# A fused graph network on eight cores: stores in another order, the last unit in tiles and halves, plain float32 instead of split products for the second pair and the last layer

### What does this kernel compute?

```python
def L0(h):                                  # graph layer with two kernels
    z_l, z_g, v = h @ W_lang.T, h @ W_grav.T, h @ W_V.T
    zn = z_l / norm(z_l)
    A_l = relu(zn @ zn.T) * not_eye
    A_g = exp(-dist2(z_g) / (2 * sigma**2)) * not_eye
    K = w_l * row_stochastic(A_l * adj) + (1 - w_l) * row_stochastic(A_g * adj)
    return (K @ v) @ W_O.T

def L12(x, wq, wk, bm):                     # attention layer, used twice
    q, k = wq @ x, wk @ x                   # 512 values each
    att = softmax(leaky_relu(q[None, :] + k[:, None]))
    return relu(adj @ (x @ att.T) + bm[:, None])

def L3(x):                                  # last graph product
    return (adj * adj).T @ x + bias

x = layernorm(x + L0(x))
x = layernorm(x + L12(x, wq1, wk1, bm1))
x = layernorm(x + L12(x, wq2, wk2, bm2))
x = layernorm(x + L3(x))
```

### What does the change do?

1. `X_PARTS` keeps only the four units of pair 0 (both layers), and `L3_PARTS` is empty: the four `Y` products of pair 1 and the two `L3` of pair 0 are plain float32. The `XS` steps of pair 1 and of layer 2 and the split of `a2` (`A2`) leave the lists of ScalarE, VectorE and GpSimd.
2. Stores are issued in the order (0,0), (1,0), (0,1), (1,1), in place of (0,0), (0,1), (1,0), (1,1).
3. In the last unit, (1,1), tile 0 has its statistics from `bn_stats` and is normalised by ScalarE; tile 1 is computed in two column halves, in two PSUM banks, with statistics half by half, and is normalised by VectorE.
4. For the units (0,0), (1,0), (0,1) both tiles of `L3N` are normalised by VectorE, in place of one by VectorE and one by ScalarE.
5. All engines' lists are re-sorted in places.

```diff
-X_PARTS = {(1, 0, 1), (1, 1, 0), (0, 1, 0), (0, 0, 0), (1, 0, 0), (0, 0, 1), (1, 1, 1), (0, 1, 1)}
-L3_PARTS = {(0, 1), (0, 0)}
+X_PARTS = {(0, 0, 0), (0, 0, 1), (0, 1, 0), (0, 1, 1)}
+L3_PARTS = frozenset()
+LAST = (1, 1)
+NORMED_BY_DVE = {(0, 1), (1, 0), (0, 0)}
# PE list, from the second layer of pair 1 on
-    QT.0.1.1 U.0.1.0.1 YA.1.1.0 YB.1.1.0
-    U.0.1.1.0 QK.1.1.0 YA.1.1.1 YB.1.1.1 QK.1.1.1 QT.1.1.0 U.0.1.1.1 QT.1.1.1 DEN.0.1.1 U.1.1.0.0 L3.0.0 DEN.1.1.0
-    U.1.1.0.1 U.1.1.1.0 DEN.1.1.1 U.1.1.1.1 L3.1.0 L3.0.1 L3.1.1
+    U.0.1.0.0 YA.1.1.0 DEN.0.1.0 YB.1.1.0 U.0.1.0.1
+    QT.0.1.1 YA.1.1.1 YB.1.1.1 QK.1.1.0 U.0.1.1.0 QK.1.1.1 QT.1.1.0 U.0.1.1.1 QT.1.1.1 U.1.1.0.0 DEN.0.1.1 DEN.1.1.0
+    U.1.1.0.1 L3.0.0 U.1.1.1.0 DEN.1.1.1 U.1.1.1.1 L3.1.0 L3.0.1 L3.1.1
# VectorE list, its end
-    L3N.0.0 L3.1.0 NRM.1.1.1 L3.0.1 L3.1.1 L3N.0.1 L3N.1.0 L3N.1.1
+    L3N.0.0 L3.1.0 NRM.1.1.1 L3.0.1 L3N.1.0 L3.1.1 L3N.0.1 LB.1.1 LC.1.1 L3N.1.1
# ScalarE list, its end
-    L3.1.0 L3.0.1 L3N.1.0 L3N.0.1 L3.1.1 L3N.1.1
+    L3.1.0 L3.0.1 L3.1.1 L3N.1.1 LR.1.1
# SyncE list, its end
-    ST.0.0 ST.0.1 ST.1.0 ST.1.1
+    ST.0.0 ST.1.0 ST.0.1 ST.1.1
...
# PE, l3: the second tile of the last unit
+                    if mt and (pair, h) == LAST:
+                        pe.wait_ge(yb[1].free, len(yb[1].count.keys))
+                        for m, into, done in zip(HALF, (b, yb[1]), (b.full, last_half)):
+                            for t in range(NT):
+                                mm = pe.matmul(into.t[:, m], a2[:, t, mt * P:(mt + 1) * P], x_after(pair, 1)[:, NT * h + t, m],
+                                               start=t == 0, stop=t == NT - 1)
+                            mm.then_inc(done, 1)
...
# ScalarE: reciprocal deviation of tile 0 (in rstd_of), norm of tile 0 (in l3n), then that of tile 1
+                    act_own.link(act, nc.scalar.activation(log_var[:, pair, s, h, 0:1], mean_var[:, pair, s, h, 0, 1:2], ACT.Ln,
+                                                           bias=eps_col[:, 0:1]))
+                    nc.scalar.activation(rstd[:, pair, s, h, 0:1], log_var[:, pair, s, h, 0:1], ACT.Exp, scale=-0.5).then_inc(rstd_known[s].sem, 1)
...
+            def last_rstd_of(pair, h):
+                act.wait_ge(last_var, 1)
+                act_own.link(act, nc.scalar.activation(log_var[:, pair, 1, h, 1:2], mean_var[:, pair, 1, h, 1, 1:2], ACT.Ln,
+                                                       bias=eps_col[:, 0:1]))
+                nc.scalar.activation(rstd[:, pair, 1, h, 1:2], log_var[:, pair, 1, h, 1:2], ACT.Exp, scale=-0.5).then_inc(last_rstd, 1)
...
# VectorE
+            def l3_last(pair, h):
+                b, t = u_banks(pair, h)[0], x2[pair][:, NT * h, :]
...
+                nc.vector.tensor_tensor(t, b.t[:], bias_bc[:], add).then_inc(b.free, 1)
+                dve.wait_ge(b.free, b.read(pair, ("L3", h)))
+                dve_own.link(dve, nc.vector.bn_stats(stats[:, pair, 1, h, 0, :], t))
+                dve_own.link(dve, nc.vector.bn_aggr(mean_var[:, pair, 1, h, 0, :], stats[:, pair, 1, h, 0, :]))
+                nc.vector.tensor_scalar(neg_mean[:, pair, 1, h, 0:1], mean_var[:, pair, 1, h, 0, 0:1], -1.0, None,
+                                        mult).then_inc(neg_mean_known[1].sem, 1)
+
+            def last_half_a(pair, h):
...
+                nc.vector.tensor_tensor(t[:, HALF[0]], b.t[:, HALF[0]], bias_bc[:, HALF[0]], add).then_inc(b.free, 1)
+                dve.wait_ge(b.free, b.read(pair, ("L3", h)))
+                nc.vector.bn_stats(stats_late[:, 0, :], t[:, HALF[0]]).then_inc(last_stats, 1)
+
+            def last_half_b(pair, h):
...
+                nc.vector.tensor_tensor(t[:, HALF[1]], yb[1].t[:, HALF[1]], bias_bc[:, HALF[1]], add).then_inc(last_stats, 1)
+                dve.wait_ge(last_stats, 2)
+                nc.vector.bn_stats(stats_late[:, 1, :], t[:, HALF[1]]).then_inc(last_stats, 1)
+                dve.wait_ge(last_stats, 3)
+                nc.vector.bn_aggr(mean_var[:, pair, 1, h, 1, :], stats_late[:]).then_inc(last_var, 1)
```

More of the change, by code:

```diff
@@ new lines @@
+    KT.0.1 GL.1.1 LT.1.0 ZG.1.0 ZG.1.1 LT.1.1 RB.1.0 KV.0.0 ZG.1.2 ZG.1.3 GG.1.0 GG.1.1 KV.0.1 YA.0.0.0 HB.1.1
+    RB.1.1 HB.1.0 V.1.0 YB.0.0.0 V.1.1 QK.0.0.0 V.1.2 V.1.3 QT.0.0.0 KT.1.0 YA.0.0.1 YB.0.0.1 KV.1.0 KT.1.1
+    U.0.0.0.0 QK.0.0.1 KV.1.1 DEN.0.0.0 U.0.0.0.1 QT.0.0.1 YA.1.0.0 YB.1.0.0 U.0.0.1.0 QK.1.0.0 U.0.0.1.1 DEN.0.0.1
+    QT.1.0.0 YA.1.0.1 YA.0.1.0 YB.1.0.1 YB.0.1.0 QK.1.0.1 U.1.0.0.0 QT.1.0.1 DEN.1.0.0 QK.0.1.0 U.1.0.0.1 YA.0.1.1
+    YB.0.1.1 U.1.0.1.0 QT.0.1.0 U.1.0.1.1 DEN.1.0.1 QK.0.1.1 U.0.1.0.0 YA.1.1.0 DEN.0.1.0 YB.1.1.0 U.0.1.0.1
@@ L45 @@
[L45 to L48, removed]
+    XA.0.0 WA.0.0 XT.0.0 WL.0.0 WL.0.1 XT.0.1 XT.0.2 WL.0.2 WL.0.3 XT.0.3 WS.0.0 WS.0.1 ZL.0.0 ZL.0.1 WS.0.2 WS.0.3
@@ new lines @@
+    ZL.0.2 WG.0.0 ZL.0.3 WG.0.1 WG.0.2 WG.0.3 WO.0.0 WO.0.1 SM.0.0 WO.0.2 WO.0.3 GE.0.0 ZG.0.0 ZG.0.1 V.0.0 V.0.1
+    V.0.2 V.0.3 XT.1.0 XT.1.1 ZG.0.2 GE.0.1 ZG.0.3 GL.0.1 GL.0.0 GG.0.0 XT.1.2 XT.1.3 HE.0.0 ZL.1.0 GG.0.1 ZL.1.1
+    HE.0.1 ZL.1.2 ZL.1.3 GE.1.0 KT.0.0 GE.1.1 KT.0.1 GL.1.0 ZG.1.0 ZG.1.1 KV.0.0 ZG.1.2 ZG.1.3 KVN.0.0 XS.0.0.0
+    GL.1.1 GG.1.1 GG.1.0 YA.0.0.0 HE.1.1 KV.0.1 HE.1.0 V.1.0 YB.0.0.0 V.1.1 KVN.0.1 XS.0.0.1 V.1.2 QK.0.0.0 TB.0.0.0
+    KT.1.0 YA.0.0.1 YB.0.0.1 V.1.3 KT.1.1 DH.0.0.0 KV.1.0 KVN.1.0 QK.0.0.1 DEN.0.0.0 KV.1.1 TB.0.0.1 YA.1.0.0
@@ new lines @@
+    YB.1.0.0 STA.0.0.0 NRM.0.0.0 XS.0.1.0 DH.0.0.1 KVN.1.1 QK.1.0.0 TB.1.0.0 DEN.0.0.1 YA.1.0.1 YA.0.1.0 YB.1.0.1
+    STA.0.0.1 NRM.0.0.1 DH.1.0.0 QK.1.0.1 YB.0.1.0 XS.0.1.1 TB.1.0.1 DEN.1.0.0 YA.0.1.1 QK.0.1.0 YB.0.1.1 STA.1.0.0
+    NRM.1.0.0 TB.0.1.0 DH.1.0.1 DEN.1.0.1 DH.0.1.0 YA.1.1.0 DEN.0.1.0 QK.0.1.1 STA.1.0.1 YB.1.1.0 NRM.1.0.1 TB.0.1.1
+    YA.1.1.1 YB.1.1.1 QK.1.1.0 TB.1.1.0 QK.1.1.1 STA.0.1.0 DH.0.1.1 NRM.0.1.0 TB.1.1.1 DH.1.1.0 DEN.0.1.1 DEN.1.1.0
+    STA.0.1.1 DH.1.1.1 STA.1.1.0 NRM.1.1.0 DEN.1.1.1 NRM.0.1.1 L3.0.0 STA.1.1.1 NRM.1.1.1 L3.1.0 L3.0.1 L3.1.1
@@ L49 @@
+    L3N.1.1 LR.1.1
     """,
     "DVE": """
[L51 to L54, removed]
@@ L60 @@
-    QM.1.1.1 QK.1.1.1 DL.0.1.1 AV.1.1.0.0 AV.1.1.0.1 RES.0.1.1 STA.0.1.1 DL.1.1.0 AV.1.1.1.0 L3.0.0 AV.1.1.1.1
-    RES.1.1.0 STA.1.1.0 DL.1.1.1 NRM.1.1.0 NRM.0.1.1 RES.1.1.1 STA.1.1.1 L3N.0.0 L3.1.0 NRM.1.1.1 L3.0.1 L3.1.1
-    L3N.0.1 L3N.1.0 L3N.1.1
+    WA.0.0 WL.0.0 WL.0.1 WL.0.2 WL.0.3 WS.0.0 ZL.0.0 WS.0.1 WS.0.2 ZL.0.1 ZL.0.2 WS.0.3 WG.0.0 ZL.0.3 WG.0.1 WO.0.0
+    WG.0.2 WO.0.1 WG.0.3 WO.0.2 SM.0.0 WO.0.3 SM.0.1 ZG.0.0 ZG.0.1 V.0.0 V.0.1 GL.0.0 LT.0.0 V.0.2 V.0.3 ZG.0.2
+    GL.0.1 GG.0.0 ZG.0.3 LT.0.1 RB.0.0 HB.0.0 RB.0.1 GG.0.1 ZL.1.0 EG.0.0 HB.0.1 ZL.1.1 EG.0.1 ZL.1.2 ZL.1.3 KT.0.0
@@ new lines @@
+    KT.0.1 GL.1.0 ZG.1.0 LT.1.0 GL.1.1 LT.1.1 RB.1.0 ZG.1.1 KV.0.0 KVN.0.0 ZG.1.2 ZG.1.3 GG.1.1 GG.1.0 KV.0.1 HB.1.0
+    HB.1.1 RB.1.1 EG.1.1 QM.0.0.0 KVN.0.1 EG.1.0 QK.0.0.0 KT.1.0 AV.0.0.0.0 AV.0.0.0.1 KV.1.0 QM.0.0.1 KT.1.1
+    QK.0.0.1 DL.0.0.0 KV.1.1 KVN.1.0 RES.0.0.0 STA.0.0.0 KVN.1.1 AV.0.0.1.0 AV.0.0.1.1 NRM.0.0.0 QM.1.0.0 QK.1.0.0
+    DL.0.0.1 AV.1.0.0.0 RES.0.0.1 STA.0.0.1 AV.1.0.0.1 QM.1.0.1 QK.1.0.1 NRM.0.0.1 DL.1.0.0 QM.0.1.0 QK.0.1.0
+    AV.1.0.1.0 RES.1.0.0 STA.1.0.0 AV.1.0.1.1 DL.1.0.1 QM.0.1.1 AV.0.1.0.0 AV.0.1.0.1 NRM.1.0.0 RES.1.0.1 DL.0.1.0
@@ L63 @@
+    QK.0.1.1 STA.1.0.1 NRM.1.0.1 RES.0.1.0 QM.1.1.0 STA.0.1.0 AV.0.1.1.0 AV.0.1.1.1 QK.1.1.0 QM.1.1.1 QK.1.1.1
+    AV.1.1.0.0 AV.1.1.0.1 NRM.0.1.0 DL.0.1.1 DL.1.1.0 AV.1.1.1.0 AV.1.1.1.1 RES.0.1.1 STA.0.1.1 RES.1.1.0 STA.1.1.0
+    DL.1.1.1 L3.0.0 NRM.1.1.0 NRM.0.1.1 RES.1.1.1 STA.1.1.1 L3N.0.0 L3.1.0 NRM.1.1.1 L3.0.1 L3N.1.0 L3.1.1 L3N.0.1
+    LB.1.1 LC.1.1 L3N.1.1
     """,
@@ L65 @@
     XA.0.0 XT.0.0 XT.0.1 XT.0.2 XT.0.3 WS.0.0 WS.0.1 WS.0.2 WS.0.3 XT.1.0 XT.1.1 XT.1.2 XT.1.3 XS.0.0.0 XS.0.0.1
-    V.1.0 V.1.1 V.1.2 V.1.3 DS.0.0.0 XS.1.0.0 DS.0.0.1 XS.1.0.1 XS.0.1.0 DS.1.0.0 XS.0.1.1 DS.1.0.1 DS.0.1.0
-    XS.1.1.0 XS.1.1.1 DS.0.1.1 XS.0.2.0 DS.1.1.0 DS.1.1.1 XS.0.2.1
+    V.1.0 V.1.1 V.1.2 V.1.3 DS.0.0.0 DS.0.0.1 XS.0.1.0 DS.1.0.0 XS.0.1.1 DS.1.0.1 DS.0.1.0 DS.0.1.1 DS.1.1.0
+    DS.1.1.1
     """,
@@ L70 @@
     XA.0.0 WA.0.0 XT.0.0 WL.0.0 XT.0.1 WL.0.1 XT.0.2 WL.0.2 XT.0.3 WL.0.3 WS.0.0 WS.0.1 WS.0.2 WS.0.3 SM.0.0 WG.0.0
-    WG.0.1 WG.0.2 WG.0.3 X0.0.0 X0.0.1 XT.1.0 XT.1.1 XT.1.2 XT.1.3 X0.1.0 X0.1.1 BI.0.0 ST.0.0 ST.0.1 ST.1.0 ST.1.1
+    WG.0.1 WG.0.2 WG.0.3 X0.0.0 X0.0.1 XT.1.0 XT.1.1 XT.1.2 XT.1.3 X0.1.0 X0.1.1 BI.0.0 ST.0.0 ST.1.0 ST.0.1 ST.1.1
     """,
@@ L236, in resnorm_kernel @@
         row_sum, sq_sum = sb("row_sum", [P, PAIRS, 2, 2, NT]), sb("sq_sum", [P, PAIRS, 2, 2, NT])
+        stats_late = sb("stats_late", [P, 2, 6])
         squares = sb("squares", [P, NT, D])
@@ L288, in resnorm_kernel @@
         x_loaded = [sem("x_loaded_0"), sem("x_loaded_1")]
+        last_half, last_stats, last_var, last_rstd = sem("last_half"), sem("last_stats"), sem("last_var"), sem("last_rstd")
         stored = [sem("stored_0"), sem("stored_1")]
@@ L456, in store @@
```

(61 more changed lines are left out.)

20 lines of the change are left out of this document (1 added, 19 removed).

### What did one profiled run look like?

The page is one execution under the profiler, slowest core; times in us unless marked ns, Lnnn a source line. Parts: engine busy times, 40 slices in busy tenths (PEclk is TensorE's granted clock), DMA queues, the critical chain, the costliest instruction groups (busy, mean ns, idle before and its releaser), DMA issues.

```text
span 234.7 us, 3399 instructions; the slowest of 8 cores (233.2 to 234.7 us)
## 1 busy us (share of the span) xinstructions
PE 219.4 (93%) x1156; PEld 167.2 (71%) x1156; DVE 160.6 (68%) x379; ACT 133.4 (57%) x305; POOL 80.6 (34%) x65
## 2 busy tenths in 40 slices
PE   7899999999899999999999999999999979999930
PEld 5768899889799999998895674866546565634510
DVE  0355796250857759489649897866888698996840
ACT  3366562222644330557771788686569974389992
POOL 0375300002600000040198339646564485450400
PEclk9999999999999999999999999999999999999985
DMA  3998791000000000000043000000000000000227
GB/s 76 198 296 263 212 271 43 0 1 0 4 0 0 3 0 3 0 1 0 3 93 131 0 3 1 0 0 1 3 1 0 0 0 0 4 0 0 89 80 190
DMA packets 6897, 11.56 MB, mean 49 GB/s; under 512 B 1248, under 2 KB 2400, under 8 KB 6880
## 3 DMA queue, kind: packets, MB, share of 16 engines
q1 hardware_dynamic: 6880, 11.35, 17.1%
HBM read 9.25 MB, written 2.10 MB: 48 GB/s over the span
## 4 chain that ended last, share of the span: by engine, by line
PE 84%; ACT 5%; DMA 4%; DVE 2%; issue 2%; SPq 1%; DVEq 0%; ACTq 0%
PE bank_p L475 26%; PE bank_g L711 12%; PE bank_u L711 12%; DMA att<-in_w_l 4%; PE bank_g L483 3%; PE bank_g L482 3%; PE bank_g L475 2%; PE bank_y L475 2%; PE bank_u L475 2%; PE bank_y L668 2%; PE bank_y L669 2%; PE bank_y L672 2%; PE bank_g L750 2%; PE bank_g L628 1%; ACT squares L873 1%
## 5 line engine op out<-in xcount | busy, mean ns | idle before, releaser
L1275 POOL TENSOR_TENSOR x_l<-x,x_h 128x512 fp32r<-128x512 f32 x12 | 15.8, 1340 | 62.1 <-ACT x_h L951 62.1
L711 PE MATMUL bank_g<-att,y_out_late 128*128 128x512 f32 x64 | 28.8, 593 | 0.1
L711 PE MATMUL bank_u<-att,y_out 128*128 128x512 f32 x64 | 28.7, 592 | 0.0
L1180 DVE TENSOR_SCALAR att<-k_exp,ab 128x512 f32<-128x512 f32 x32 | 22.3, 748 | 8.1 <-ACT k_exp L927 7.7
L828 ACT ACTIVATE z_h<-bank_p 128x512 fp32r<-128x512 f32 x14 | 8.4, 597 | 23.1 <-PE bank_p L475 19.8
L1046 DVE SCALAR_TENSOR_TENSOR z_l<-z_h,bank_p 128x512 fp32r<-128x512 f32 x14 | 9.6, 684 | 16.8 <-ACT z_h L828 16.7
L711 PEld LDWEIGHTS bank_g<-att,y_out_late 128*128 128x128 f32 x64 | 11.8, 189 | 12.6 <-issue 11.0
L711 PEld LDWEIGHTS bank_u<-att,y_out 128*128 128x128 f32 x64 | 11.6, 190 | 12.0 <-issue 11.8
L475 PE MATMUL bank_p<-xt_h,wg_h 128*128 128x256 f32 x64 | 18.2, 284 | 0.0
L475 PE MATMUL bank_p<-xt_h,wg_l 128*128 128x256 f32 x64 | 18.0, 281 | 0.0
L475 PE MATMUL bank_p<-xt_l,wg_h 128*128 128x256 f32 x64 | 18.0, 281 | 0.0
(11 more groups left out here) (245 smaller groups left out, 645.2 us busy)
## 6 DMA issues: line engine op xcount, KB each, us to landing
x<-in_w_o SPq DMA_DIRECT2D x4, 256.0 KB, 6.3
x<-in_w_v SPq DMA_DIRECT2D x4, 256.0 KB, 7.5
wg_stage<-in_w_g SPq DMA_DIRECT2D x4, 256.0 KB, 8.2
x<-in_xn SPq DMA_DIRECT2D x2, 512.0 KB, 6.5
x_late<-in_xn SPq DMA_DIRECT2D x2, 512.0 KB, 5.8
out<-x SPq DMA_DIRECT2D x4, 256.0 KB, 2.8
out<-x_late SPq DMA_DIRECT2D x4, 256.0 KB, 4.0
xt_in<-in_xt SPq DMA_DIRECT2D x3, 256.0 KB, 8.0
```

What stands on the lines that cost most here:

```text
L711: mm = pe.matmul(b.t[:], y_out[pair][:, h, i, y_cols(layer, ot)], att[n][:, i, :], start=i == 0, stop=i == KD - 1)
L1180: nc.vector.tensor_scalar(att[n][:, i, :], k_exp[n][:], ab[:, pair, h, 0, i:i + 1], ab[:, pair, h, 1, i:i + 1], mult, vmax).then_inc(att_v ...
L1275: nc.gpsimd.tensor_tensor(x_l[pair][:, t, :], x_of(pair, layer)[:, t, :], f32(x_h[pair][:, t, :]), ALU.subtract).then_inc(x_lo.sem, 1)
```

### What were the times without the change?

| | before |
|---|---|
| time, median of 3 runs | 237.37 us (237.31 to 237.72) |
| time of the profiled execution | 236.53 us, span of its slowest core 234.7 us |
| spans of the 8 cores | 233.2 to 234.7 us, granted clock 0.985 to 0.992 |
| PE busy | 219.4 us (93%) |
| VectorE, ScalarE, GpSimd busy | 160.6, 133.4, 80.6 us |
| chain that ended last | PE 84%, ScalarE 5%, DMA 4%, VectorE 2% |
| stores, issue to landing | 256 KB each, median 2.8 us (pair 0), 4.0 us (pair 1) |

### What was expected?

The prediction took TensorE to set the pace up to the last matmul (busy 93%). Its terms, 3.2 us of work less 1.3 of waits and 1.1 at the end, gave +0.8 us: 238.1 us, range 236.0 to 239.4 us.

### Faster or slower?

The edit saved 1.4% of the run time.

| | before | after |
|---|---|---|
| time, median of all four runs | 237.34 us | 234.35 us |
| the same without the after kernel's run of 268.55 us | 237.34 us | 233.83 us |
| ratio after / before, 95% interval | | 0.9858 (0.9816 to 0.9901) |
| span of the slowest core | 234.7 us | 232.0 us |
| PE busy | 219.4 us (93%) | 222.2 us (96%) |

A forecast was written before the change was run, and what follows sets the result against it.

The forecast's parts named there:

- Added work: On TensorE: four plain y products add 0.5 us each, two plain last graph products 0.6 us each, 3.2 us in all.
- Waits closed: Around the second pair's last y product: new order and shorter chains close 1.3 us of the 0.47 and 1.50 us waits.
- Work of the other engines: Up to the last matmul: work taken from ScalarE, VectorE and GpSimd was already hidden behind TensorE; no gain counted.
- The chain at the end: Last matmul to last normalised tile, 5.1 us: halves and bn_stats save 0.6 us, with VectorE's unit (0,1) norms falling into it.
- The last store: Last normalised tile to end of span, 4.2 us: less traffic ahead of the last store saves 0.5 us.
- The rival with both waits closed in full and 2.5 us gained at the end: Whole kernel: half tiles about 2 us earlier, 3.2 - 2.0 - 2.5 = -1.3 us, 236.1 us; chance of faster 0.35.

### Why was the forecast wrong?

The forecast said slower by 0.8 us, to 238.1 us: 3.2 us of matmul work added, 1.3 us of waits closed, 1.1 us gained at the end. The kernel became faster, 237.34 to 234.35 us (ratio 0.9858, interval 0.9816 to 0.9901).

**The main cause of the gain is the end of the kernel, above all that the tiles of unit (1,0) are normalised and stored early.** From the last matmul to the end of the span the cores took 5.17 + 4.63 us before and 4.11 + 3.18 us after (medians), 2.5 of the 2.65 us by which the median span fell. Putting the old end back into the changed kernel gave 4.93 + 4.81 us and a ratio of 0.9983 to the kernel before, with an interval that includes 1. Putting back only the store order gave 235.77 us and took the last part from 3.18 to 4.87 us, while TensorE's stretch (99.53 us) and the chain (4.11 us) stayed. The order pays only together with the earlier norms: in the kernel before, the second tile of unit (1,0) was normalised at 227.23 us and its stores went out from 227.74 on, so another order could have sent them at most half a microsecond sooner. In the kernel after both tiles are ready at 223.4.

**Added work: right.** The step was that six products in plain float32, in place of three fp32r products each, cost 0.5 us more for a y product and 0.6 us for a last graph product, 3.2 us in all. In the trace after, a plain y product takes 3.48 us (134.65 to 138.13) and a plain graph product 3.44 us; the split ones took about 2.95 and 2.8. That is 4 x 0.53 + 2 x 0.64 = 3.4 us. With the products alone made plain, the stretch from the first attention product to the last matmul grew by 4.05 us (99.65 to 103.70) and the time to 240.77 us (1.0171): the work and some more wait. Plain float32 in this kernel is 8 records of 0.43 us for four matmuls of 512 columns at a granted clock of 1.00, so 4 cycles of 2.4 GHz for each column (3.43 us x 2400 / 2048 columns). The Trainium skill, page FP8 and Floating Point Precision, section TensorE Precision Notes, states four passes through the array for true FP32; the trace agrees, with 4 cycles for each column.

**Waits closed: the first step that failed, mis-sized by 2.2 us.** The step took two waits of 0.47 and 1.50 us at VectorE's maxima, let 1.3 us of them close, and counted nothing else. TensorE's stretch was 99.65 us before and 99.56 us after. Against 3.4 us of added work, 3.5 us must have been closed, not 1.3. Both waits closed in full, and so did one of 0.3 us for a copy of y. And they were larger than the listed idle time, which counts from the modelled end of the last matmul, while undisturbed matmuls overlap (0.28 us long, 0.12 us apart in a split y product). From start to start on core 0, the three held TensorE for 0.72, 1.68 and 0.53 us: the matmul after the longest wait starts 1.75 us after the one before it (189.94 to 191.69), where 0.12 is usual. That is 2.9 us in place of 2.2. Most of what is left of the 3.5 us stood at three products of the softmax denominators (0.2 to 0.3 us each), where the trace lists no wait. With the new end alone in the kernel before, the same count holds: one wait listed as 0.7 us lengthened the stretch by 0.96 us.

Not the products closed the waits but the re-sorted lists of all engines. With plain products and the old lists, 2.7 us of wait stood at the same place. With the new lists and the old end the stretch is 4.17 us shorter than that. One move alone, the last y product of the second pair ahead of an attention product, made things worse: 102.84 us with split and 107.98 us with plain products. The y product then waited for the splits (1.5 and 1.8 us), or for the norm (1.5 us) and ScalarE's copies (4.2 us), whose places in their lists hadn't moved, and behind these waits the granted clock fell to 1.2 GHz for a while, which is about 1.6 us of each loss. With the splits put back into the new lists the stretch took 118.95 us, with 6.1 us of wait for GpSimd's rests and 5.3 us for a denominator on ScalarE, and the lower clock after them. So the plain products aren't shown to be needed for the new order: at the places tried the splits don't fit, and other places weren't tried.

**Work of the other engines: put at nothing, which doesn't hold everywhere.** The step was that what the change takes from ScalarE, VectorE and GpSimd was hidden behind TensorE. But VectorE's norm of one tile took 0.54 us with GpSimd idle and 1.5 us beside a GpSimd instruction. With the new end alone, and the splits still there, two norms took 2.04 us partly beside GpSimd's split of `x`, in place of 1.00 us in the kernel after, and they stood ahead of the norm that the last graph product waited for.

**The chain at the end: the right sign, too small by 0.46 us, and for another reason.** The step was 5.1 us from the last matmul to the last norm, shortened by halves and `bn_stats`, but by 0.6 us only, since VectorE's two norms of unit (0,1) fall ahead of the half tile. They do: the trace has them at 225.02 to 226.01, and the first half is taken only at 225.93. The gain was 1.06 us (5.17 to 4.11), and little of it is the halves. With the last unit in whole tiles again the chain was 4.32 us, so tiles and halves are worth 0.21 us. The step from the old end in the changed kernel (4.93 us) to that (4.32 us) is 0.61 us; it comes with moving norms of other units from ScalarE to VectorE, which lets ScalarE start the statistics of the last unit earlier. Before, the last unit's mean was known at 226.33, but ScalarE was still normalising unit (0,1) and began the last unit's squares at 227.24. The remaining 0.24 us (5.17 to 4.93) came with the plain products: with them alone the chain was 4.93 us. The forecast saw VectorE's new load and not ScalarE's relief.

**The last store: the second step that failed, mis-sized by 0.95 us.** The step was 0.5 us for "less traffic ahead". It was 1.45 us: the last store of a core landed 4.2 us after its issue before and 2.7 us after (medians of the cores). Before, six stores of 256 KB were issued within 4 us (226.80 to 230.86). After, unit (1,0) leaves 2.6 us ahead of the other four, at 223.4. With only the old order in the changed kernel the last store took 4.4 us. The trace of the kernel before shows six stores of 256 KB, 1.6 MB, in the last 8 us of each core; the forecast put down a number without working one out from them.

The Trainium skill, page DMA: Bandwidth & Descriptors, section Latency and other measured facts, says that access to HBM takes longer under high load and that a lighter load makes the fixed cost of a DMA smaller. The trace agrees in direction: the stores of the second pair had a median of 3.0 us with two of them out of the way early, 4.9 us with all six together (slowest cores). The same page, section Anatomy of one DMA, gives about 2.0 us plus the bytes at 436 GB/s, a fit to DMAs issued by GpSimd; an estimate from it for one store of 256 KB is 2.6 us, and the single stores here took 2.5 us at the least. Whether the excess is queueing in the core's own DMA engines or traffic of the other cores wasn't told apart.

**The range.** The forecast's sum is 237.37 + 0.8 = 238.2 us, written as 238.1. 236.0 to 239.4 us missed the time by 1.7 us at its lower end. The rival with both waits closed in full and 2.5 us gained at the end, 236.1 us, had the size of the end's gain, though by another way (half tiles 2 us earlier), and most of the closed waits; it lacked 1.5 us of closed time. With the measured terms the sum is +3.4 - 3.5 - 1.06 - 1.45 - 0.2 (ahead of the first attention product) = -2.8 us. The median span fell by 2.65 us and the two profiled executions differ by 2.7 us. The runs' medians fell by 3.0 to 3.5 us; the rest of that isn't explained by the traces.

**What stands apart.** The new end put alone into the kernel before shortened the two last parts by 0.6 and 1.35 us, but the ratio was 0.9973 (0.9930 to 1.0016), because the last graph product then waited for a norm that came later on VectorE, at a cost of 0.96 us. The parts of this change don't add up one by one; the lists have to fit them.

### What carries over to other kernels?

Stores that are ready should leave at once: where one issuing engine keeps a fixed list, a ready store held behind one that isn't ready meets the last stores at the end, and that was worth more here (1.7 us) than splitting the last unit in halves (0.2 us). It has to be ready first: here its norm had to move as well. When hand-sorted lists are changed as a whole, take the waits that a profile names as the least that can be won: measure a stop from the start of one matmul to the start of the next, and compare the length of a stretch with the work in it. A step moved in one engine's list without its copies, norms and splits in the others can cost more than the wait it was to close.

### What did the runs show of the hardware that was not expected?

- The same 256 KB store lands 2.7 to 3.0 us after its issue when few are in flight and 4.0 to 4.9 us (medians of the slowest cores) when six are issued within 3.3 to 4 us on every core; the last part of the span then also varies by more than a microsecond between cores of one run (3.9 to 5.4 us before, 3.0 to 3.6 us after).
- VectorE's norm of a 128 x 512 float32 tile took 0.54 us with GpSimd idle (72 tiles) and 1.5 us, nearly three times as long, beside a GpSimd instruction (16 tiles; kernel before, all cores).
- Where TensorE waited 1.5 and 1.8 us (one y product moved, split products), or 1.5 and 4.2 us (plain), its granted clock fell to 1.2 GHz for a while on all eight cores, right behind the waits or at the end of the second, which cost about 1.6 us. In the kernels before and after, with waits of 0.3, 0.5 and 1.5 us or none in the stretch up to the last matmul, it stayed at 2.4 GHz there. That the waits caused the fall is inferred from this comparison.
- Between the first attention product and the last matmul, eight cores with the same lists differ by 0.25 us or less in nearly 100 us (99.51 to 99.76 after), although that stretch began up to 1.8 us apart. Such a stretch resolves terms that the times of the runs can't. Where the clock fell, the cores differ by 1 to 1.8 us.
